# A decoder layer on eight cores: the second half of the memory weights turned by TensorE

## What was changed

The grams of the second half are no longer transposed on VectorE. Instead TensorE multiplies them, 32 rows at a time, with a table `tri_d` that holds the mask and an identity (or with the identity for the sums), so that they lie turned and masked in banks 2 and 3, where VectorE reads them. The weights of the first half are turned by TensorE in the same way and copied out by ScalarE. All four groups of rows of the last gram are copied by ScalarE. The last projection and the last features go ahead of the second gram of the first half, `beta` is taken after the first sums, and one context block is done in the middle of the value projections. The numbers of filler matmuls change.

```diff
@@ -49,7 +49,7 @@
 NEG = -1.0e9
 Q_ACT = (1, 2)
 EPS_DVE = ((0, 0), (0, 1), (2, 1))
-GRAM_ACT = (2, 2, 4, 3)
+GRAM_ACT = (2, 2, 4, 4)
 CONTEXT = (0, 2, 1, 3)
 ROW_FLOOR = 1e-5 * float(np.sqrt(LN_EPS))
 ROUND = 12582912.0
@@ -74,7 +74,10 @@
     uses += [(("rows",), 6)]
     uses += [(("v", k), 7 - k % 2) for k in range(PAIRS // 2)]
     uses += [(("vo", k, e), (0, 6)[k % 2] + e) for k in range(PAIRS // 2) for e in range(2)]
-    uses += [((kind, n), 2 + 2 * (m % 2) + k) for m, n in enumerate(CONTEXT) for k, kind in enumerate(("xk", "xv"))]
+    for m, n in enumerate(CONTEXT):
+        if m == 3:
+            uses += [(("turned",), 4)]
+        uses += [((kind, n), 4 - 2 * (m % 2) + k) for k, kind in enumerate(("xk", "xv"))]
     uses += [(("wmean",), 0), (("crow",), 0)]
     number, table = {}, {}
     for use, bank in uses:
@@ -143,10 +146,11 @@
         rl, ex = feat[:, 0], feat[:, 1]
         KQ = sb("KQ", [P, NC, B, PC + 1, 2, T])
         DG = sb("DG", [P, NC, T1, 2, B])
-        gh = sb("gh", [P, NC, 2 * T, T1])
+        gh = sb("gh", [P, 2 * T, T1])
+        tri_d = sb("tri_d", [P, T, 2 * T])
         bsig = sb("bsig", [H, TOK])
         beta = sb("beta", [P, NC, T])
-        gx = sb("gx", [P, NC, 2 * T, T])
+        gx = sb("gx", [P, 2 * T, T])
         gw = sb("gw", [P, NC, 2 * T, T])
         gm = sb("gm", [P, NC, T, T])
         yt = sb("yt", [P, NC, T, T])
@@ -204,6 +208,7 @@
         ps = stack.enter_context(nc.psum_tensor("ps", [P, 8, 512], F32))
         p_qk = ps[:, 0:2, :]
         p_att = [ps[:, 6 + g, 0:D] for g in range(NG)]
+        p_gh, p_ghs = ps[:, 2, :].rearrange("p (s n) -> p n s", n=2 * T), ps[:, 3, 0:2 * T]
         p_x1T = [ps[:, 2 + j, 0:P] for j in range(TILES)]
         p_q = [[ps[:, 4 + 2 * j + n, 0:P] for n in range(2)] for j in range(TILES)]
         p_s = [ps[:, k, :] for k in range(4)]
@@ -234,8 +239,9 @@
         gram_full = sem("gram_full")
         gram_act, gram_dve = sem("gram_act"), sem("gram_dve")
         beta_sent, beta_in = sem("beta_sent"), sem("beta_in")
-        gh_ready = sem("gh_ready")
-        wt_ready = sem("wt_ready")
+        gh_ready, gh_turned, gh_taken = sem("gh_ready"), sem("gh_turned"), sem("gh_taken")
+        tri_ready, gram_part = sem("tri_ready"), sem("gram_part")
+        wt_ready, wf_ready = sem("wt_ready"), sem("wf_ready")
         side_raw, side_masked, side_sent = sem("side_raw"), sem("side_masked"), sem("side_sent")
         att_full = sem("att_full")
         xs_biased = sem("xs_biased")
@@ -421,8 +427,8 @@
             pe.wait_ge(kq_ones, 1)
             grams(0)
             project_qk(6)
+            project_qk(7)
             grams(1)
-            project_qk(7)
 
             def values(k):
 
@@ -461,6 +467,23 @@
                                           xw_s[:, 2, :], start=True, stop=True)
                 produced(mm, ("xv", n))
 
+            def turn_second(*pair):
+
+                if pair[0] == 0:
+                    pe.wait_ge(gram_act, NQ + 1)
+                    pe.wait_ge(tri_ready, 1)
+                    pe.wait_ge(lay_in, 16)
+                pe.wait_ge(gram_part, pair[-1] + 1)
+                for s in range(T1):
+                    for k in pair:
+                        q = slice(32 * k, 32 * k + 32)
+                        block = DG[q, 1, s].rearrange("p e b -> p (e b)")
+                        if s < T:
+                            mm = nc.tensor.matmul(ps[q, 2, 2 * T * s:2 * T * s + 2 * T], block, tri_d[q, s, :], start=True, stop=True)
+                        else:
+                            mm = nc.tensor.matmul(p_ghs[q], block, row_b[q, :], start=True, stop=True)
+                mm.then_inc(gh_turned, 1)
+
             pe.wait_ge(wv_in, 16)
             values(0)
             pe.wait_ge(rows_in, 48)
@@ -471,37 +494,52 @@
                 grams(n)
             values(1)
             values(2)
+            turn_second(0, 1)
+            turn_second(2, 3)
             values(3)
             pe.wait_ge(wo_in, 16)
 
             pe.wait_ge(relu_done, PAIRS)
             pe.wait_ge(exp_done, PAIRS)
+            pe.wait_ge(gram_dve, NQ)
+            pe.wait_ge(ctx_in, 16)
+            pe.wait_ge(xw_in, 16)
             for k in range(PAIRS // 2):
                 project_values(k)
-            pe.wait_ge(gram_act, 2 * NQ)
-            pe.wait_ge(gram_dve, NQ + 1)
-            pe.wait_ge(ctx_in, 16)
-            pe.wait_ge(xw_in, 16)
-            for n in CONTEXT[0:2]:
-                context_keys(n)
-                context_values(n)
+                if k == 1:
+                    context_keys(CONTEXT[0])
+                    context_values(CONTEXT[0])
+            pe.wait_ge(gh_taken, 1)
+            context_keys(CONTEXT[1])
+            context_values(CONTEXT[1])
             pe.wait_ge(wsum_ready, 3)
             produced(nc.tensor.matmul(take(("wmean",))[:, 0:3], ones[:, :], wsum[:, :], start=True, stop=True), ("wmean",))
             context_keys(CONTEXT[2])
             context_values(CONTEXT[2])
-            pe.wait_ge(bv_ready, 1)
-            o = take(("crow",))[:, 0:D]
-            nc.tensor.matmul(o, ones[0:1, :], rows_1[:, 2, :], start=True, stop=False)
-            produced(nc.tensor.matmul(o, bv[:, :], xw_s[:, 3, :], start=False, stop=True), ("crow",))
-
             for k in range(PAIRS // 2):
                 for e in range(2):
                     drained(pe, ("vo", k, e))
             for g in range(NG):
                 nc.tensor.matmul(p_att[g], id_s[:, :], xn[:, g, :], start=True, stop=False)
+            keep_warm(3, 1)
+            pe.wait_ge(wf_ready, 1)
+            o = take(("turned",))
+            for t in range(T):
+                for k in range(PC):
+                    q = slice(32 * k, 32 * k + 32)
+                    mm = nc.tensor.matmul(o[q, 2 * B * t:2 * B * t + 2 * B], wf[q, 0, t].rearrange("p f s -> p (f s)"), row_b[q, :],
+                                          start=True, stop=True)
+            produced(mm, ("turned",))
+            pe.wait_ge(bv_ready, 1)
+            o = take(("crow",))[:, 0:D]
+            nc.tensor.matmul(o, ones[0:1, :], rows_1[:, 2, :], start=True, stop=False)
+            produced(nc.tensor.matmul(o, bv[:, :], xw_s[:, 3, :], start=False, stop=True), ("crow",))
             for c in range(NC):
-                keep_warm((5, 5)[c], 1)
-                pe.wait_ge(wt_ready, c + 1)
+                keep_warm((2, 4)[c], 1)
+                if c == 0:
+                    drained(pe, ("turned",))
+                else:
+                    pe.wait_ge(wt_ready, 1)
                 for g in range(NG):
                     for e in range(2):
                         for q in range(PC):
@@ -696,7 +734,10 @@
                     nc.scalar.activation(*gram_sums(n, lo, min(lo + 2, GRAM_ACT[n])), ACT.Copy)
                 for k in range(GRAM_ACT[n]):
                     last = nc.scalar.activation(*gram_rows(n, k), ACT.Copy)
-                last.then_inc(gram_act, 1)
+                    if n == 2 * NQ - 1:
+                        last.then_inc(gram_part, 1)
+                if n < 2 * NQ - 1:
+                    last.then_inc(gram_act, 1)
 
             features(0)
             filled(act, ("beta",))
@@ -705,8 +746,8 @@
                 features(u)
             copy_grams(0)
             features(6)
+            features(7)
             copy_grams(1)
-            features(7)
 
             def copy_values(k):
                 filled(act, ("v", k))
@@ -736,19 +777,24 @@
                     filled(act, ("vo", k, e))
                     freed(nc.scalar.activation(head_rows(k // 2, e, k % 2), bank(("vo", k, e)).rearrange("p (b d) -> p b d", b=4),
                                                ACT.Copy), ("vo", k, e))
+                if k == 1:
+                    act.wait_ge(cols_in, 16)
+                    copy_keys(CONTEXT[0])
+                    copy_context_values(CONTEXT[0])
             act.wait_ge(fw_in, 16)
             for k in range(3):
                 nc.scalar.activation(fw_b[:, k, :], fw_f[:, k, :], ACT.Abs, accum_out=wsum[:, k:k + 1]).then_inc(wsum_ready, 1)
-            act.wait_ge(cols_in, 16)
             act.wait_ge(ones_set, 1)
             nc.scalar.activation(bv[:, :], ones[:, :], ACT.Identity, scale=xc_s[:, 2:3]).then_inc(bv_ready, 1)
-            for n in CONTEXT[0:2]:
-                copy_keys(n)
-                copy_context_values(n)
+            copy_keys(CONTEXT[1])
+            copy_context_values(CONTEXT[1])
             filled(act, ("wmean",))
             freed(nc.scalar.activation(wraw[:, :], bank(("wmean",))[:, 0:3], ACT.Copy, scale=1.0 / (FF * D)), ("wmean",))
             copy_keys(CONTEXT[2])
             copy_context_values(CONTEXT[2])
+            filled(act, ("turned",))
+            freed(nc.scalar.activation(wt[:, 0].rearrange("p n t -> p t n"), bank(("turned",)).rearrange("p (t n) -> p t n", n=2 * B),
+                                       ACT.Copy), ("turned",))
             act.wait_ge(xw_in, 16)
```

(71 more changed lines are left out.)

## What the kernel has to compute

```python
x = x + _L0_attn_ref(_layernorm(x), ...)    # the change acts here
x = x + _L0_xattn_ref(_layernorm(x), ctx_1024, mask, fside, ...)
x = x + _L0_ffn_ref(_layernorm(x), ...)

def _L0_attn_ref(h, w_qkvb, w_o, ln_g, ln_b):   # 16 heads of 64
    q, k, v, beta = jnp.split(qkvb, [D_HEAD, 2 * D_HEAD, 3 * D_HEAD], axis=-1)
    beta = jax.nn.sigmoid(beta)
...
    q = jax.nn.elu(q) + 1.0
    k = jax.nn.elu(k) + 1.0
    k = k / jnp.sum(k, axis=-1, keepdims=True)
    q = q / jnp.sum(q, axis=-1, keepdims=True)
    denom_acc = jnp.cumsum(k, axis=2)
    shifted = jnp.concatenate([jnp.zeros_like(denom_acc[:, :, :1]), denom_acc[:, :, :-1]], axis=2)
    key_denom = jnp.einsum('bhld,bhld->bhl', shifted, k)
    key_denom = jnp.concatenate([jnp.ones_like(key_denom[:, :, :1]), key_denom[:, :, 1:]], axis=2)[..., None]
    beta = beta * key_denom
    k = k / (key_denom + EPS)
    denominator = jnp.einsum('bhld,bhld->bhl', denom_acc, q)[..., None]
    # step t: W += beta_t (v_t - W k_t) k_t^T ; out_t = W q_t
    layer_out = _fast_weight_memory(q, k, v, beta)
    layer_out = SCALE * layer_out / (denominator + EPS)
    attn_out = layer_out @ w_o.T
    return _layer_norm(h + attn_out, ln_g, ln_b)
```

## Baseline

| what | us |
|---|---|
| time, median of 3 runs | 88.48 (86.89 to 92.39) |
| time of the profiled execution | 86.81 |
| its span on the slowest core, from first to last instruction | 84.7 |
| busy: PE, weight loads, DVE, ACT, POOL | 73.0, 58.2, 61.3, 53.7, 16.2 |
| the chain that ended last: share of DVE, PE, DMA | 33%, 32%, 14% |

### One profiled run, no edit

One profiled execution on the slowest core, in us unless ns is written; L12 is line 12 of the kernel. 1 busy time (PEld: TensorE's weight loads), 2 busy tenths in 40 slices (PEclk: granted clock), 3 DMA queues, 4 the chain that ended last, 5 costly groups with the idle time before them and its releaser, 6 DMA issues.

```text
span 84.6 us, 3032 instructions; the slowest of 8 cores (83.4 to 84.7 us)
## 1 busy us (share of the span) xinstructions
PE 73.0 (86%) x1199; PEld 58.2 (69%) x1200; DVE 61.3 (72%) x266; ACT 53.7 (63%) x133; POOL 16.2 (19%) x54
## 2 busy tenths in 40 slices
PE   5999789998958899999769977999999979698850
PEld 5987457775936687768656957878888867496620
DVE  0620455877799999999977957699799467497950
ACT  2324798886796769999952335599888708606310
POOL 3370300810006000022004620000000006347200
PEclk9999999999999999999999999999999999999999
DMA  1799689998700002122200000000000000000001
GB/s 33 176 152 164 180 211 340 249 264 298 267 20 8 4 8 62 15 45 77 95 23 8 0 0 0 4 0 8 0 8 0 0 0 8 0 0 4 0 16 47
DMA packets 3931, 5.91 MB, mean 70 GB/s; under 512 B 1211, under 2 KB 2766, under 8 KB 3790
## 3 DMA queue, kind: packets, MB, share of 16 engines
q1 hardware_dynamic: 3550, 5.56, 25.0%
q10 hardware_dynamic: 368, 0.16, 0.8%
HBM read 5.45 MB, written 0.28 MB: 68 GB/s over the span
## 4 chain that ended last, share of the span: by engine, by line
DVE 33%; PE 32%; DMA 14%; SPq 10%; issue 4%; ACT 3%; DVEq 0%
DMA beta<-beta_scratch 8%; PE ps L387 7%; DMA beta_scratch<-bsig 6%; PE ps L569 5%; DVE yt L1080 5%; DVE pr_s L1071 5%; PE ps L557 5%; PE ps L546 4%; PE ps L582 3%; SPq L329 3%; DVE wt L1090 2%; PE ps L528 2%; DVE small L1038 2%; DVE wf L1088 2%; ACT pb L790 2%
## 5 line engine op out<-in xcount | busy, mean ns | idle before, releaser
L387 PE MATMUL ps<-ones 128*128 128x128 f32 x116 | 18.9, 308 | 1.0 <-DVE ones L969 1.0
L387 PEld LDWEIGHTS ps<-ones 128*128 128x128 f32 x116 | 16.6, 216 | 2.0 <-DVE ones L969 1.0
L790 ACT ACTIVATE pb<-sc,mx 128x128 f32<-128x128 f32 x32 | 10.1, 390 | 1.9 <-DVE mx L1188 1.8
L981 DVE SCALAR_TENSOR_TENSOR KQ<-feat 128x512 f32<-128x512 f32 x8 | 5.5, 692 | 7.5 <-ACT feat L690 7.5
L690 ACT ACTIVATE feat<-ps 128x512 f32<-128x512 f32 x16 | 8.4, 593 | 2.8 <-PE ps L380 2.8
L1188 DVE CUSTOM_DVE_ANT_0 sc<-ps,side_r,mq 128x128 f32<-128x128 f32 x32 | 9.0, 347 | 0.8 <-PE ps L546 0.8
L380 PE MATMUL ps<-xT,wqk_s 128*128 128x256 f32 x32 | 8.5, 404 | 1.0 <-DMA wqk_s<-in_wqk 0.6
L380 PEld LDWEIGHTS ps<-xT,wqk_s 128*128 128x128 f32 x32 | 5.8, 200 | 2.9 <-DMA wqk_s<-in_wqk 1.1
L800 ACT ACTIVATE pt<-ps 128x512 f32<-128x512 f32 x6 | 3.5, 591 | 3.9 <-PE ps L557 3.9
L460 PEld LDWEIGHTS ps<-xw_s,ctx_s 128*128 128x128 f32 x32 | 4.3, 191 | 2.0 <-issue 1.7
L1080 DVE TENSOR_TENSOR yt<-yt,pr_s 128x15 f32<-128x15 f32 (+11 forms) x33 | 5.3, 199 | 0.0
(11 more groups left out here) (167 smaller groups left out, 147.1 us busy)
## 6 DMA issues: line engine op xcount, KB each, us to landing
ctx_s<-in_ctxT SPq DMA_DIRECT2D x1, 1024.0 KB, 8.9
fw_f<-in_fw SPq DMA_DIRECT2D x1, 768.0 KB, 8.7
wqk_s<-in_wqk SPq DMA_DIRECT2D x2, 256.0 KB, 5.2
wqk_s<-in_wqk SPq DMA_DIRECT2D x1, 512.0 KB, 7.7
wv_s<-in_wv SPq DMA_DIRECT2D x1, 512.0 KB, 10.1
wo_s<-in_wo SPq DMA_DIRECT2D x1, 512.0 KB, 6.8
side_r<-side_scratch SPq DMA_DIRECT2D x2, 256.0 KB
tri_s<-in_tri SPq DMA_DIRECT2D x2, 128.0 KB, 8.5
```

The source lines that it names most:

```text
L387: nc.tensor.matmul(ps[:, k, 0:P], ones[:, :], ones[:, :], start=True, stop=True)
L790: last = nc.scalar.activation(pb[:, u % 2, i, :], sc[:, u % 2, i, :], ACT.Exp, bias=mx[:, u % 2, i:i + 1], scale=-1.0)
L981: nc.vector.scalar_tensor_tensor(out=KQ[:, u // PC, :, SLOTS[u % PC]].rearrange("p b a t -> p b (a t)"), in0=ex[:, u % 2, :].rearrange("p ...
```

## A guess before measuring

It took VectorE as the bound up to the attention output, with TensorE taking over and ending the stage at 43.95 us, 0.75 earlier; taken as 1.0 us off 86.81 to 86.89, this gave 86.0 us, range 84.4 to 88.2.

## Timing with the edit

The edit cost 5.8% of the run time.

The change makes the kernel slower. Over four runs of each the time went from a median of 88.04 us to 92.53 us (91.70 to 93.35); the ratio is 1.0584, 95% interval 1.0517 to 1.0651. The execution profiled after took 92.05 us.

What follows compares the result with a forecast made beforehand.

Steps and rivals of the forecast that it cites:

- TensorE would take the end of the stage over from VectorE: End of the attention output: TensorE, not VectorE, sets it at 43.95 us, 0.75 us earlier than before, taken as 1.0.
- VectorE would end near 40.1 us: VectorE's work up to the attention output: dropped waits and transposes end it near 40.1 instead of 43.95, a 3.9 us gain.
- Small passes go at 17 ns each, so 136 more cost 2.2 us and delay the projections by 0.9: Second grams' turns on TensorE: 136 passes at 17 ns take 2.2 us and push the value projections back about 0.9.
- ScalarE's sums of the feed-forward weights: After the value projections: these sums end 3.1 us later, near 36.3 us, and hold TensorE until then.
- The turned first weights would cost 2.1 us: Behind the weight mean on TensorE: turning the first half's weights is 128 passes, 2.1 us.
- From the matmul that takes the mean of the feed-forward weights to the attention output 7.65 us: Last TensorE stretch: mean and context block 1.9, residual and warm matmuls 0.85, turned weights 2.1, constant row 0.6, halves 2.2.
- The two halves with their fillers: End of the stage on TensorE: both attention halves and their filler matmuls take 2.2 us.
- The strongest way to be slower: Small turns on the full TensorE run at, say, 25 ns a pass, adding over 2 us: 88.1 us.

## Afterwards

### Why the prediction was wrong

The prediction was that TensorE would take over from VectorE as the engine that ends the stage (everything up to the attention output), a little earlier than before, for 86.0 us (84.4 to 88.2). It was 92.53 us, and slower by 5.8%.

**The main cause is the supply of instructions to TensorE.** The 68 matmuls that turn the second grams are 136 passes (a pass is one weight load and one matmul), 272 instructions, put ahead of 256 small passes of the value projections. TensorE runs these projections at 16 ns a pass, a block of 256 instructions in 2.04 us; the next block was there only 3.3 to 3.9 us after the one before it had begun, and each stall ended 1.2 to 1.6 us after a packet of 16.4 KB on the instruction queue had landed. So it stalled at block edges: 0.52 and 1.80 us on the slowest core, with 1.23 us at an earlier edge. With 9 long filler matmuls in place of the 68 small ones, TensorE equally busy, the ratio to the kernel before fell from 1.0584 to 1.0285, some 2.6 us of the 5 lost, and the stalls fell from 2.17 to 0.19 us on the median core. With the second grams given back to VectorE altogether the ratio was 1.0081. On the median core the stage ended 3.9 us later than before, 1.5 us later with the fillers and 1.0 us later without the turns. So the supply is about half of the loss in time, and 2.4 of 3.9 us on the median core. And the stalls belong to the count of instructions and not to a place: with 32 more passes put ahead of everything, those that still showed had moved by 31 or 32 passes.

Point by point:

- *TensorE would take the end of the stage over from VectorE.* Right. VectorE's last transpose ends at 43.04 us and the stage at 50.23; without the fillers around the attention halves the kernel is 2.6 us faster (ratio 1.0290).
- *VectorE would end near 40.1 us.* Wrong: 43.04, and 41.87 on the median core (43.31 before). The terms given for it do not reach 40.1 either: 0.89, 1.14, 0.55, 0.5 and 1.05 saved, less 0.8, are 3.3 us and not 3.9. On the slowest core the turned grams came at 28.6 us, not at 26.2, behind a stall of 1.23 us and a lowered clock, and VectorE waited 1.87 us for them. On four cores it did not wait for them, and still ended only at 41.2 to 42.0; which of the other savings was smaller there was not taken apart. It did not cost time, as TensorE was later still.
- *Small passes go at 17 ns each, so 136 more cost 2.2 us and delay the projections by 0.9.* This is the step that failed: the sum has no term for a stall between blocks of instructions. The busy time was as said, and most of it fell into a hole of 1.35 us in which TensorE had waited for ScalarE. The rate was read on one core of the kernel before, from the second of two groups of 128 projection passes (2.18 us), ahead of which TensorE had waited 1.34 us, and taken as one that can be kept up; beyond a block the instructions don't come that fast. On four other cores of that kernel the same group took 2.45 us, and on two a stall of 0.3 us stood in it. The prediction foresaw ScalarE's sums of the feed-forward weights, for which TensorE waits, near 36.3 us (by its own terms 33.6 + 3.1 = 36.7: it put the end of the projections at 33.2 without saying why). With long fillers in place of the turns they are taken at 36.7, as the sum had it, and in the changed kernel at 39.4 (medians of the cores).
- *The turned first weights would cost 2.1 us.* Too much: 1.22 us for 128 passes, 9.5 ns each, and with VectorE doing them the stretch was 1.21 us shorter on every core. They stand behind long matmuls, and no stall went with them.
- *From the matmul that takes the mean of the feed-forward weights to the attention output 7.65 us.* It was 8.96 on every core. The two halves with their fillers were put at 2.2 us and took 3.7 (44.09 to 47.81 on core 0): six fillers alone are 1.5 us. Corrected for this, and without any stall, the attention output would have ended near 45.7 us (36.7 + 8.96) against 44.5 before: 1.2 us later, not earlier, and with the long fillers in place of the turns the kernel was in fact still 2.9% slower than before (1.8 to 3.9). The sign was lost here already, the size at the stalls.
- *The strongest way to be slower: small turns slower than 17 ns a pass, 88.1 us.* The place was right, the mechanism wrong: at full clock each pass was as fast as said, and the engine stood still between blocks.

What the clock adds: on the slowest core the granted clock fell to 0.50 (1.2 of 2.4 GHz) about 1 us after the end of the stall of 1.23 us, and 8 passes of the values took 3.1 us there instead of 2.0.

Windows of the kernel after, slowest core (window, its length, busy time and count of PE, weight loads, DVE, ACT, POOL, then granted clock, DMA share, GB/s):

```profile
21.20:22.20 1.00, 1.00 (x72) 1.00 (x74) 0.90 (x3) 0.18 (x1) 0.00 (x0) 1.00 0.92 311
22.20:23.20 1.00, 1.00 (x48) 0.94 (x40) 0.93 (x3) 0.96 (x4) 0.00 (x0) 0.53 0.83 322
23.20:24.20 1.00, 1.00 (x6) 0.83 (x3) 0.97 (x3) 0.95 (x4) 0.00 (x0) 0.50 0.33 113
```

That adds 1.1 us to that core: from the end of the stall to the first turn it took 5.2 us, and 4.1 us on core 5, where a stall of 1.15 us was followed by no fall of the clock. It is part of why the slowest core lost 5.5 us and the median core 3.9. Cores 3, 4 and 7 had a granted clock of 0.50 too, for about 3.4 us from 27 us on (core 7: from 28.6 us). There it made the first 128 projection passes last 2.7 to 3.0 us instead of 2.0, and the stall behind them was 0.43 to 0.69 us, where the cores at full clock had 1.25 to 1.80: the next block came no later for it. Why the clock fell on these four cores and not on the others stays open.

What stays open: the last 0.8% (0.7 us) with the second grams on VectorE. In that run stalls of 0.63 us were left on the median core (0.10 before), and TensorE waited 0.4 to 1.6 us on six of the cores for the first weights and then went through the turn, its copy, the constant row, both halves and six fillers one after another; how the 0.7 us divide between the stalls and this chain was not tried.

### What to carry to other kernels

Before small matmuls are moved onto TensorE, count the instructions around them and not only their time: here a block of 128 passes done in less than about 3.5 us in a dense stretch was followed by a stall for about the difference, so a long matmul or another engine's transpose was cheaper than 68 small matmuls that took the same time on paper. Behind a stretch of long matmuls the same kind of work cost its busy time alone, 1.21 us for 128 passes; that is one place, and in the kernel with the long fillers two cores stalled 0.85 and 0.99 us in the attention halves. And a rate read from one short group is a rate for that length: before it is multiplied, look for where the trace breaks a group off with no releaser, as it did in a few cores of the kernel before (0.2 to 0.5 us).

### What the runs showed of the hardware

- TensorE stalled with no releaser at fixed distances of 127 recorded passes, and 32 extra passes at the start moved the stalls that still showed by 31 or 32 passes. In the quiet part the end of one such stall in small passes and the end of the next lay 3.3 to 3.9 us apart in the changed kernel, and up to 4.1 us with the first weights on VectorE.
- Each of 120 such stalls in eight kernels ended 1.1 to 1.6 us after a packet on the instruction queue had landed.
- While the bulk loads ran it varied more. The block edge at 20 us cost 0 to 1.23 us after the change, with a DMA share of 0.6 to 1.1 from 19 to 21 us on all cores, those without a stall among them; the same edge moved 31 passes earlier cost 1.75 to 5.3 us on all cores. The packet ahead of its end took 0.9 to 1.2 us, no longer than in the quiet part, but began only at 16.9 to 23.3 us. That the bulk transfers hold the instruction transfers up fits this, but no run took the bulk transfers away.
- 64 instructions put ahead of everything, 36 tiny passes for 4 long ones, made the kernel 7 us slower than the changed one (99.91 us, one run); the first stall had grown, and TensorE ran at the lower clock for 6 to 10 us.
- Behind the idle stretch of 4.46 us the granted clock was 0.50 for over 9 us although TensorE was busy all that time; behind one of 1.23 us it fell to 0.50 about 1 us after work had begun again, and behind one of 1.15 us on another core it stayed at 1.00.
